# Rounding the fourth gelu bank on VectorE, with a new order of stages in the first layers of an 8-core graph network

## The chip, the cores and the metric

One Trainium2 chip, all 8 of its cores. Each core takes 16 of the 128 graphs (64 nodes, 128 features) and runs the same program on its own data; the cores exchange nothing. The metric is the device time in microseconds of the slowest core. TensorE's granted clock has two levels here, 1.2 and 2.4 GHz; a mean of 1.00 in a stretch is the higher one throughout, 0.50 the lower.

## What is computed

Four layers in a row, each added to x after a layer norm without weights:

```python
x = x + _L0_gnn_ref(_layernorm(x), adj, ...)   # graph attention, elu
x = x + _L0_ffn_ref(_layernorm(x), ...)        # shared + 8 experts, top 2
x = x + _L1_gnn_ref(_layernorm(x), adj, ...)   # graph attention, gelu
x = x + _L1_ffn_ref(_layernorm(x), ...)        # slices, a scan, back to nodes
```

The second one is what the change is about. All nine feed-forward products are computed for every token, and a mask weighs the eight of the experts:

```python
shared = gelu(x @ W1s + b1s) @ W2s + b2s
mask   = ...                                   # top 2 of softmax(x @ Wr)
h      = gelu(einsum('bsd,edf->bsef', x, W1p) + b1p)
priv   = einsum('bsef,efd->bsed', h, W2p) + b2p
return shared + einsum('bsed,bse->bsd', priv, mask)
```

Arithmetic is fp32; the kernel splits the operands of the large products into two bf16 halves (hi and lo) and adds three bf16 products.

## The kernel before

**Tiles.** A core has 1024 tokens, in 8 tiles of 128, two groups of four (512 tokens). A stage of group 1 carries a prime: A6 is of group 0, A6' of group 1. The inputs of the second layer norm, transposed, are h2hi and h2lo (128 features by 512 tokens).

**Two blocks.** The first one runs the first attention (A stages), the nine products for two groups (18 units), and the second attention (C stages). The second block is the last layer (F, X, DT, Z and S stages). In each block a table (FIRST_ORDER, LAST_ORDER) lists for every engine its stages in order; each engine's program is written out in that order, and semaphores between the engines do the rest. An engine executes strictly in order, so a stage that waits holds up all that stands behind it in its row.

**One expert product (unit).** W-e: SyncE loads 512 KB of weights to a stage buffer, VectorE casts them to w_hi (L885), GpSimd subtracts for w_lo (L429). H-e on TensorE: 12 matmuls into four PSUM banks psH[0..3], three for each (L529 to L531), 512 columns each. H-e on ScalarE: two gelus for each bank, one to g_hi in bf16 (L651), one in place in PSUM in fp32 (L652). L-e on VectorE: g_lo = psH - g_hi for each bank (L752). Y-e on TensorE: 48 matmuls (L542 to L544) from g_hi and g_lo to one of two psY banks. T-e on VectorE: multiplies with the mask and adds into X (L768; L761 for the shared product). H of the next unit waits bank by bank for L of the present one; Y waits for all four banks of L and for the T of the unit before.

**The front.** Until the first product can start, a group goes through: layer norm (A1 to A3), scores (A4), softmax, the product with W (A6, L580), the transposes of the probabilities (A7, L587), the attention product (A8, L593), elu (z, ez; L804 to L813), the second layer norm (A9 to A13; L157 writes xh_a), transposes (A14, L600), router scores (A15, L607), h2hi and h2lo (A16; L829, L831). In the waits of this chain TensorE executes dummy products on a tile of zeros: Hot-n (L616, n of them) and Warm-0 to Warm-2 (L621: 4, 5 and 4, each released by a step of the elu and the layer norm). P0-0 is a product of W_x with W_slice for the last layer (L634, L636); it needs small loads (K2 on SyncE) and a centring on GpSimd (L486). P1 to P6 prepare other weights of the last layer: casts, subtractions and loads.

**Order on SyncE.** A6 waits for five small loads, four of which are stage K1.

Of the kernel before, what the change touches and what calls it, by code (L numbers as in the profile page):

```python
# [71 lines left out]
def after(eng, sem, count):  # L72

    if count > 0:
# [12 lines left out]
    "tensor": """Hot-12 Hot-1 Hot-1 K1 A3 A4 Hot-7 A6 A7 A8 Hot-5 Warm-0 P0-0 Warm-1 Warm-2 A14 A15 Hot-2 H-0 A3' H-1 Y-0 H-2 A4'  # L87
        A6' Y-1 A18 A7' A8' A19 H-3 Y-2 H-4 Y-3 H-5 A14' Y-4 A15' H-6 Y-5 H-7 Y-6 H-8 Y-7 H-0' Y-8 A18' H-1' A19' Y-0'
        H-2' Y-1' C3 H-3' C4 H-4' Y-2' H-5' Y-3' C6 Y-4' C8 H-6' Y-5' H-7' Y-6' H-8' C12 Y-7' Y-8'""",
    "scalar": """K0 A3 E6 A6 A7 A10 A14 A15 P5-0 A16 H-0 H-1 A3' H-2 E6' A6' M0 P3-0 A18 A7' P6-0 P5-1 A10' H-3 H-4 P3-1 H-5 A14'  # L90
        P2-0 A15' P4-0 A16' H-6 H-7 H-8 P6-1 H-0' A18' H-1' P5-2 H-2' M0' C3 H-3' H-4' C6 P3-2 C7 H-5' C8 H-6' P5-3 H-7'
        H-8' C12 P6-2 P6-3""",
    "gpsimd": """P1-0 P1-1 P1-2 P1-3 K0 A1 P0-0 P1-4 W-0 A12 A1' W-1 W-2 P1-5 W-3 P5-0 W-4 W-5 A12' P0-1 P6-0 W-6 W-7 W-8 P5-1 C1
        C10 P6-1 P5-2 Z0 P5-3 P0-2 P4-0 P6-2 P6-3""",
    "vector": """K0 A0 A1 A2 A4 K1 A5 A4' W-0 A7 A9 A11 B11 A12 A0' A13 W-1 W-2 A15 A16 A1' P1-0 A17 A2' P1-4 L-0 R-0 W-3 L-1 A5'
        R-1 P1-1 W-4 L-2 A7' A9' M2 W-5 T-0 T-1 A11' P3-0 L-3 B11' A12' T-2 L-4 A13' W-6 W-7 T-3 L-5 C4 A16' A15' T-4
        W-8 L-6 A17' T-5 L-7 T-6 R-0' L-8 R-1' T-7 L-0' T-8 C0 P1-2 L-1' M2' C1 T-0' C2 P1-3 L-2' L-3' P3-1 C5 P2-0 L-4'
        T-1' T-2' C7 T-3' L-5' T-4' C9 C10 L-6' T-5' C11 L-7' T-6' L-8' C12 T-7' T-8'""",
# [878 lines left out]
def last_weights_loads(tsb, m, dram):  # L977
# [36 lines left out]
    "tensor": """Fa-0 Fa-1 Fa-2 Fb-0 C3' C4' Fc-0 Fb-1 Fa-3 Ft-0 C6' Fc-1 Ft-1 C8' Fb-2 Ft-2 Fc-2 Fb-3 C12' Fc-3 Fa-0' DT Fa-1'  # L1014
        X-0 Ft-3 Fa-2' Fb-0' X-1 Fb-1' X-2 Ft-0' Fc-0' X-3 X-4 Ft-1' Fa-3' DA Fb-2' Sm-0 Sx-0 Fc-1' Sx-1 Ft-2' Sm-1 Sx-2
        Sx-3 Sm-2 Fb-3' Z-0 Ft-3' Fc-2' Z-1 Sa-0 Fc-3' Z-2 Sm-3 Sa-1 Sb-0 X-0' Z-3 Sb-1 Sc-0 Sa-2 DT' X-1' Sc-1 Sd-0
        X-2' Se-0 Sb-2 X-3' Sa-3 Sc-2 X-4' Sd-1 DA' Sg-0 Sd-2 Se-1 Sx-0' Sm-0' Sb-3 Sx-1' Sx-2' Sa-0' Sm-1' Sc-3 Z-0'
        Sd-3 Se-2 Sg-1 Se-3 Sg-2 Sa-1' Sx-3' Sg-3 Sm-2' Sb-0' Z-1' Sa-2' Sb-1' Sc-0' Z-2' Sc-1' Sd-0' Sm-3' Sa-3' Sb-2'
        Se-0' Sd-1' Sg-0' Sc-2' Z-3' Sb-3' Se-1' Sd-2' Sc-3' Sg-1' Se-2' Sd-3' Sg-2' Se-3' Sg-3'""",
# [808 lines left out]
```

## Time and profile before

| | us |
|---|---|
| median of 3 runs | 321.15 (320.08 to 321.86) |
| the profiled execution | 323.44 |
| its span, on the slowest core (1) | 321.7 |
| spans of the others | 315.2 to 320.7 |
| first product's first matmul to the last addition, core 0 | 26.05 to 143.3 |

TensorE is busy for 292.2 us of core 1's 321.7 (91%), VectorE for 241.3 (75%), ScalarE for 204.3 (64%), GpSimd for 100.0 (31%). These shares are means over stages with different limits: ScalarE's 64% come from a first half in which it is nearly always busy and a second in which it mostly isn't. To say what a change is worth one has to read the stretch in which it stands, and on the cores that end last.

### The profile page before, as it was taken

Reading aid. Unit: us, or ns where it says so; the run is one execution under the profiler, and the core shown is the slowest. Engines: PE = TensorE matmul, PEld = TensorE weight load, DVE = VectorE, ACT = ScalarE, POOL = GpSimd, SP = SyncE. Lnnn points to the kernel's source line nnn. Section 1 sums busy time; section 2 is a strip of 40 time slices with the busy share of each in tenths; the row PEclk is TensorE's granted clock in tenths of the full one; section 3 lists DMA queues with packets and bytes.
Section 4 is the critical chain, followed back from the end, with each engine's and each line's share of the span. In section 5 each row is a group of like instructions: output and inputs, shape, how many; then the busy total and the mean of one; then the engine's idle time right before and its main releaser. Section 6 shows DMA issues by size and latency. Waiting matters only on the chain.

```text
span 321.7 us, 7453 instructions; the slowest of 8 cores (315.2 to 321.7 us)
## 1 busy us (share of the span) xinstructions
PE 292.2 (91%) x2895; PEld 190.2 (59%) x2895; DVE 241.3 (75%) x624; ACT 204.3 (64%) x367; POOL 100.0 (31%) x113
## 2 busy tenths in 40 slices
...
DMA packets 8618, 12.00 MB, mean 37 GB/s; under 512 B 3771, under 2 KB 5317, under 8 KB 8582
## 3 DMA queue, kind: packets, MB, share of 16 engines
...
## 4 chain that ended last, share of the span: by engine, by line
PE 32%; DVE 12%; issue 4%; POOL 2%; ACT 1%; SPq 1%; DMA 1%; ACTq 0%; POOLq 0%; DVEq 0%
PE bank L1070 6%; PE bank L1072 6%; PE bank L1071 6%; PE bank L1251 2%; PE bank L1294 2%; PE bank L1308 2%; POOL swbd L1435 1%; PE bank L1231 1%; PE bank L1268 1%; PE bank L1200 1%; DVE cv L1565 1%; DVE U L1502 1%; DVE rowmax_d L1468 1%; SPq L1658 1%; PE bank L1135 1%
## 5 line engine op out<-in xcount | busy, mean ns | idle before, releaser
L651 ACT ACTIVATE g_hi<-bank,b 128x512 bf16<-128x512 f32 x72 | 52.0, 722 | 1.8 <-PE bank L531 1.5
L752 DVE TENSOR_TENSOR g_lo<-bank,g_hi 128x512 bf16<-128x512 f32 x72 | 46.2, 682 | 8.0 <-ACT bank L652 7.8
L652 ACT ACTIVATE bank<-bank,b 128x512 f32<-128x512 f32 x72 | 50.4, 700 | 0.0
L542 PE MATMUL bank<-w_hi,g_hi 128*128 128x128 bf16 x288 | 49.2, 219 | 0.5 <-DVE g_lo L752 0.5
L544 PE MATMUL bank<-w_hi,g_lo 128*128 128x128 bf16 x288 | 49.2, 219 | 0.0
L543 PE MATMUL bank<-w_lo,g_hi 128*128 128x128 bf16 x288 | 49.2, 219 | 0.0
L542 PEld LDWEIGHTS bank<-w_hi,g_hi 128*128 128x128 bf16 x288 | 28.2, 98 | 2.2 <-DVE g_lo L752 0.7
L543 PEld LDWEIGHTS bank<-w_lo,g_hi 128*128 128x128 bf16 x288 | 28.2, 98 | 1.5
L529 PE MATMUL bank<-h2hi,w_hi 128*128 128x512 bf16 x72 | 27.4, 380 | 1.7 <-DVE g_lo L752 1.4
L544 PEld LDWEIGHTS bank<-w_hi,g_lo 128*128 128x128 bf16 x288 | 28.2, 98 | 0.0
L531 PE MATMUL bank<-h2hi,w_lo 128*128 128x512 bf16 x72 | 27.3, 379 | 0.0
L530 PE MATMUL bank<-h2lo,w_hi 128*128 128x512 bf16 x72 | 27.3, 379 | 0.0
L1435 POOL TENSOR_TENSOR swbd<-em_d,rden_d 64x512 f32<-64x512 f32 x8 | 12.3, 1543 | 41.2 <-DVE rden_d L1482 41.2
L429 POOL TENSOR_TENSOR w_lo<-w_stage,w_hi 128x1024 bf16<-128x1024 f32 x9 | 19.5, 2171 | 16.4 <-DVE w_hi L885 15.3
L1444 POOL TENSOR_TENSOR xd<-xtok,fd 128x512 f32<-128x512 f32 x8 | 10.0, 1248 | 39.9 <-DVE attT_c L1612 39.9
L1427 POOL TENSOR_TENSOR delta<-diag,dtm 128x512 f32<-128x512 f32 x16 | 18.1, 1152 | 5.2 <-DVE dtm L1545 4.6
L768 DVE SCALAR_TENSOR_TENSOR X<-bank,mask,X 128x128 f32<-128x128 f32 x64 | 17.9, 341 | 1.6 <-PE bank L544 1.3
L1070 PE MATMUL bank<-UT_hi,inw_hi 128*128 128x512 bf16 x40 | 15.2, 380 | 0.0
L1072 PE MATMUL bank<-UT_hi,inw_lo 128*128 128x512 bf16 x40 | 15.2, 379 | 0.0
L1071 PE MATMUL bank<-UT_lo,inw_hi 128*128 128x512 bf16 x40 | 15.2, 379 | 0.0
L1070 PE MATMUL bank<-inw_hi,UT_hi 128*128 128x16 bf16 (+1 forms) x64 | 14.9, 277 | 0.0
L1071 PE MATMUL bank<-inw_lo,UT_hi 128*128 128x16 bf16 (+1 forms) x64 | 14.8, 275 | 0.0
...
## 6 DMA issues: line engine op xcount, KB each, us to landing
...
```

Of the source, the lines that this page charges most:

```text
L529: pe.matmul(psH[k][:], m.w_hi[:, e, f], m.h2hi[:, at], start=True, stop=False)
L530: pe.matmul(psH[k][:], m.w_hi[:, e, f], m.h2lo[:, at], start=False, stop=False)
L531: pe.matmul(psH[k][:], m.w_lo[:, e, f], m.h2hi[:, at], start=False, stop=True).then_inc(c.hidden_ps, 1)
L542: pe.matmul(out, m.g_hi[e % 3][:, k, tok(t)], m.w_hi[:, e, d], start=(k == 0), stop=False)
L543: pe.matmul(out, m.g_hi[e % 3][:, k, tok(t)], m.w_lo[:, e, d], start=False, stop=False)
L544: last = pe.matmul(out, m.g_lo[e % 3][:, k, tok(t)], m.w_hi[:, e, d], start=False, stop=(k == FFC - 1))
L651: act.activation(m.g_hi[e % 3][:, k, :], psH[k][:], ACT.Gelu, bias=bias)
L652: act.activation(psH[k][:], psH[k][:], ACT.Gelu, bias=bias).then_inc(c.gelu, 1)
L752: dve.tensor_tensor(m.g_lo[e % 3][:, k, :], psH[k][:], m.g_hi[e % 3][:, k, :], ALU.subtract).then_inc(p.lo, 1)
L1070: pe.matmul(out, l_hi, r_hi, start=start, stop=False)
L1071: pe.matmul(out, l_hi, r_lo, start=False, stop=False)
L1072: return pe.matmul(out, l_lo, r_hi, start=False, stop=stop)
```

## The change

**1. The fourth bank of every unit.** For bank 3 ScalarE no longer writes g_hi. It only does the gelu in place in PSUM; VectorE then copies the bank to g_hi in bf16, waits for its own copy (semaphore cast), and subtracts. VectorE also waits for the Y of two units before, which read the buffer that it writes.

**2. A new FIRST_ORDER.** The stages are the same ones. Warm-0 to Warm-2 have 5, 7 and 5 dummies instead of 4, 5 and 4.

**3. Keep.** A new stage of the last block: n dummy products on h3hi into bank 5, 24 in all, placed between the first F stages.

```diff
             def Warm(_g, k):
                 pe.wait_ge((s.z, s.x1, s.veps2)[k], 1)
-                for _ in range((4, 5, 4)[k]):
+                for _ in range((5, 7, 5)[k]):
...
                 for k in range(FFC):
                     after(act, c.hidden_ps, FFC * unit + k + 1)
                     bias = m.b1[:, e * FFC + k:e * FFC + k + 1]
-                    act.activation(m.g_hi[e % 3][:, k, :], psH[k][:], ACT.Gelu, bias=bias)
+                    if not cast_on_vector(unit, k):
+                        act.activation(m.g_hi[e % 3][:, k, :], psH[k][:], ACT.Gelu, bias=bias)
                     act.activation(psH[k][:], psH[k][:], ACT.Gelu, bias=bias).then_inc(c.gelu, 1)
...
                     after(dve, c.gelu, FFC * unit + k + 1)
+                    if cast_on_vector(unit, k):
+                        after(dve, u.y_ps, unit - 2)
+                        dve.tensor_copy(m.g_hi[e % 3][:, k, :], psH[k][:]).then_inc(m.cast, 1)
+                        m.casts += 1
+                        dve.wait_ge(m.cast, m.casts)
                     dve.tensor_tensor(m.g_lo[e % 3][:, k, :], psH[k][:], m.g_hi[e % 3][:, k, :],
                                       ALU.subtract).then_inc(p.lo, 1)
...
+            def Keep(_g, n):
+                for _ in range(n):
+                    pe.matmul(bk[5][:], m.h3hi[:, 0:P], m.h3hi[:, 0:GW], start=True, stop=True)
```

cast_on_vector is true for bank 3 and false for the others. The start of the last block's row for TensorE, before and after:

```
Fa-0        Fa-1        Fa-2        Fb-0 C3'        C4' Fc-0 Fb-1 Fa-3        Ft-0 C6' Fc-1 Ft-1 C8'        Fb-2        Ft-2        Fc-2
Fa-0 Keep-4 Fa-1 Keep-5 Fa-2 Keep-2 Fb-0 C3' Keep-2 C4' Fc-0 Fb-1 Fa-3 Keep-1 Ft-0 C6' Fc-1 Ft-1 C8' Keep-3 Fb-2 Keep-4 Ft-2 Keep-3 Fc-2
```

**What moved.** TensorE in the front, before (A3 and A4 of group 0 stand ahead of this; L616 is Hot, L621 Warm, L634 and L636 P0-0, L600 and L607 A14 and A15):

```order
L616 MATMUL bank<-zeros 128x512 x7
L580 MATMUL bank<-W,hT_a 128x128 x4
L587 MATMUL bank<-ident,p_a 128x128 x4
L593 MATMUL bank<-wh_a,attT_a 128x128 x4
L616 MATMUL bank<-zeros 128x512 x5
L621 MATMUL bank<-zeros 128x512 x4
L634 MATMUL bank<-b_slice,end_row 128x512
L636 MATMUL bank<-W_sT,W_x 128x64 x8
L621 MATMUL bank<-zeros 128x512 x9
L600 MATMUL bank<-ident,xh_a 128x128 x4
L607 MATMUL bank<-Wr,hT_a 64x8 x8
```

and after (lines of the changed kernel are five higher):

```order
L585 MATMUL bank<-W,hT_a 128x128 x4
L621 MATMUL bank<-zeros 128x512 x7
L592 MATMUL bank<-ident,p_a 128x128 x4
L598 MATMUL bank<-wh_a,attT_a 128x128 x4
L621 MATMUL bank<-zeros 128x512 x5
L626 MATMUL bank<-zeros 128x512 x17
L605 MATMUL bank<-ident,xh_a 128x128 x4
L612 MATMUL bank<-Wr,hT_a 64x8 x8
```

The product with W stands ahead of the seven dummies, P0-0 is gone from the front, and 17 dummies instead of 13 stand between the attention product and the transposes.

P0-0 is found again behind the second unit's H; this is the end of that H, P0-0, and A4 of group 1:

```order
L534 MATMUL bank<-h2hi,w_hi 128x512
L535 MATMUL bank<-h2lo,w_hi 128x512
L536 MATMUL bank<-h2hi,w_lo 128x512
L639 MATMUL bank<-b_slice,end_row 128x512
L641 MATMUL bank<-W_sT,W_x 128x64 x8
L178 MATMUL bank<-hT_a,wa 64x256 x2
L181 MATMUL bank<-wa,hT_a 64x64 x8
```

The scores of group 1 (L178, L181) and all that stands behind them on TensorE now wait for it.

VectorE around the first unit's subtractions, before (L157 is A2', L866 to L868 the router):

```order
L157 TENSOR_SCALAR xh_a<-X,mv_a,rstd_a 128x128 x4
L936 TENSOR_SCALAR neg_a<-neg_a 128x16
L752 TENSOR_TENSOR g_lo<-bank,g_hi 128x512 x4
L866 TENSOR_REDUCE top<-rw 128x4
L867 TENSOR_TENSOR hit<-rw,top 128x32
L868 TENSOR_TENSOR hit<-hit,rank 128x32
```

and after:

```order
L162 TENSOR_SCALAR xh_a<-X,mv_a,rstd_a 128x128 x4
L896 CAST w_hi<-w_stage 128x1024
L926 TENSOR_SCALAR temp<-temp 128x8
L928 RECIPROCAL itemp<-temp 128x8
L801 TENSOR_SCALAR keep_a<-adj_a 128x256
L763 TENSOR_TENSOR g_lo<-bank,g_hi 128x512 x3
L760 CAST g_hi<-bank 128x512
L763 TENSOR_TENSOR g_lo<-bank,g_hi 128x512
```

A weight cast (W-2), two small operations (P1-0) and the mask of group 1 (A4') now stand between the second group's layer norm and the first g_lo, and the cast of g_hi stands among the subtractions.

GpSimd in the front, before (L486 is P0-0's centring, L447 builds masks, L417 and L421 are layer norms, L429 is W):

```order
L417 TENSOR_TENSOR rstd_a<-veps_a,minus_half 128x4
L486 TENSOR_TENSOR W_x<-W_x,W_x_end 64x8x127
L447 AFFINE_SELECT near_wide<-near_wide 128x64 x4
L429 TENSOR_TENSOR w_lo<-w_stage,w_hi 128x1024
L421 TENSOR_TENSOR rstd_a<-veps_a,minus_half 128x4
L417 TENSOR_TENSOR rstd_a<-veps_a,minus_half 128x4
L429 TENSOR_TENSOR w_lo<-w_stage,w_hi 128x1024 x2
```

and after:

```order
L422 TENSOR_TENSOR rstd_a<-veps_a,minus_half 128x4
L434 TENSOR_TENSOR w_lo<-w_stage,w_hi 128x1024
L426 TENSOR_TENSOR rstd_a<-veps_a,minus_half 128x4
L434 TENSOR_TENSOR w_lo<-w_stage,w_hi 128x1024
L422 TENSOR_TENSOR rstd_a<-veps_a,minus_half 128x4
L434 TENSOR_TENSOR w_lo<-w_stage,w_hi 128x1024
L491 TENSOR_TENSOR W_x<-W_x,W_x_end 64x8x127
```

The three subtractions for the first weights are spread out, one of them ahead of the second group's layer norm, and the centring stands behind them. W-1 waits for the second layer norm of group 0 (xh_a of A13), W-2 for the first of group 1, as before.

SyncE issues K1 ahead of the first weights (W-0) instead of behind them, and the loads of the last layer's weights (P6-0, P1-0, P6-1, P0-0) ahead of W-3.

## Rows read from the trace of the kernel before

**Rows 1.** Spans of cores 0, 1 and 6.

```profile
core 0: 315.2 us, clock 1.000
...
core 1: 321.7 us, clock 0.968
...
core 6: 320.7 us, clock 0.962
```

**Rows 2.** Stretches, core 0: length, busy PE, PEld, DVE, ACT, POOL; clock; DMA; GB/s.

```profile
50.00:80.00 30.00, 28.52 (x322) 20.17 (x323) 27.74 (x70) 29.45 (x51) 14.59 (x8) 1.00 0.27 89
80.00:110.00 30.00, 29.63 (x303) 20.02 (x302) 24.88 (x70) 28.59 (x51) 1.01 (x1) 1.00 0.01 2
...
26.00:142.00 116.00, 109.44 (x1213) 79.38 (x1212) 97.13 (x262) 113.11 (x202) 40.16 (x31) 1.00 0.19 60
```

**Rows 3.** Costliest groups, core 1: busy us, mean ns, idle before and its releaser.

```profile
L752 DVE TENSOR_TENSOR g_lo<-bank,g_hi 128x512 bf16<-128x512 f32 x72 | 46.2, 682 | 8.0 <-ACT bank L652 7.8
...
L529 PE MATMUL bank<-h2hi,w_hi 128*128 128x512 bf16 x72 | 27.4, 380 | 1.7 <-DVE g_lo L752 1.4
```

**Rows 4.** Timeline, core 0: start, duration, engine, line; idle before in brackets.

```profile
123.25 0.69 ACT L651 ACTIVATE g_hi<-bank,b 128x512 bf16<-128x512 f32 x1
123.83 0.65 ACT L652 ACTIVATE bank<-bank,b 128x512 f32<-128x512 f32 x1
...
126.46 2.48 DVE L752 TENSOR_TENSOR g_lo<-bank,g_hi 128x512 bf16<-128x512 f32 x4
...
24.84 0.43 DVE L829 CAST h2hi<-hT_a 128x512 bf16<-128x512 f32 x1 [0.16 <-ACT hT_a L698]
25.30 0.69 DVE L831 TENSOR_TENSOR h2lo<-hT_a,h2hi 128x512 bf16<-128x512 f32 x1
```

**Rows 5.** Timeline, core 1, the front on TensorE, and xh_a on VectorE.

```profile
13.18 1.13 PE L580 MATMUL bank<-W,hT_a 128*128 128x128 f32 x8 [1.40 <-DMA W<-in_L_gnn_W]
...
17.02 2.08 PE L593 MATMUL bank<-wh_a,attT_a 128*128 128x128 f32 x8 [0.86 <-ACT attT_a L688]
...
25.41 3.72 PE L621 MATMUL bank<-zeros 128*128 128x512 bf16 x9
28.97 0.60 PE L600 MATMUL bank<-ident,xh_a 128*128 128x128 f32 x4
...
25.12 1.11 DVE L157 TENSOR_SCALAR xh_a<-X,mv_a,rstd_a 128x128 f32<-128x128 f32 x4 [0.35 <-POOL rstd_a L421]
```

**Rows 6.** Timeline, core 6, the same places: copy, layer norm, transposes.

```profile
14.74 0.59 ACT L673 COPY wh_a<-bank 128x512 f32<-128x512 f32 x1 [0.91 <-PE bank L580]
...
24.14 1.12 DVE L157 TENSOR_SCALAR xh_a<-X,mv_a,rstd_a 128x128 f32<-128x128 f32 x4 [0.36 <-POOL rstd_a L421]
...
26.19 1.00 PE L600 MATMUL bank<-ident,xh_a 128*128 128x128 f32 x4
```

**Rows 7.** Two stretches of core 1, columns as in rows 2.

```profile
15.00:20.00 5.00, 4.07 (x15) 2.98 (x16) 0.77 (x2) 0.76 (x2) 4.01 (x6) 0.50 0.17 65
...
180.00:185.00 5.00, 4.67 (x36) 2.15 (x36) 3.23 (x6) 1.64 (x3) 0.00 (x0) 0.50 0.01 3
```

**Rows 8.** Timeline, core 0: P0-0 on TensorE.

```profile
17.89 1.12 PE L634 MATMUL bank<-b_slice,end_row 1*128 1x512 f32 x2
18.94 2.00 PE L636 MATMUL bank<-W_sT,W_x 64*128 64x64 f32 x16
```

**Rows 9.** Timeline, core 0: TensorE's longest wait among the products.

```profile
30.90 0.66 PE L568 MATMUL bank<-ident,xh_a 128*128 128x128 f32 x4 [2.08 <-DVE xh_a L157]
```

**Rows 10.** Timeline, core 0: GpSimd's subtraction and VectorE's layer norm, at once.

```profile
27.87 2.12 POOL L429 TENSOR_TENSOR w_lo<-w_stage,w_hi 128x1024 bf16<-128x1024 f32 x1
...
28.01 2.83 DVE L157 TENSOR_SCALAR xh_a<-X,mv_a,rstd_a 128x128 f32<-128x128 f32 x4 [0.40 <-POOL rstd_a L417]
```

**Rows 11.** Timelines, core 0, then core 1: VectorE's last addition of a product.

```profile
142.17 1.13 DVE L768 SCALAR_TENSOR_TENSOR X<-bank,mask,X 128x128 f32<-128x128 f32 x4 [1.32 <-PE bank L544]
...
147.60 1.13 DVE L768 SCALAR_TENSOR_TENSOR X<-bank,mask,X 128x128 f32<-128x128 f32 x4 [1.32 <-PE bank L544]
```

More of the change, by code:

```diff
@@ L86 @@
 FIRST_ORDER = {
[L87 to L98, printed above, removed]
@@ L99 @@
-    "sync": """K0 W-0 K1 K2 W-1 K3 W-2 P5-0 P0-0 W-3 P6-0 P6-1 P5-1 W-4 P1-0 W-5 W-6 W-7 W-8 P5-2 P6-2 P5-3 P7-0 P1-1 P6-3""",
+    "tensor": """Hot-12 K1 Hot-1 Hot-1 A3 A4 A6 Hot-7 A7 A8 Hot-5 Warm-0 Warm-1 Warm-2 A14 A15 Hot-2 H-0 A3' H-1 P0-0 A4' H-2 Y-0
+        A6' A18 A7' A19 A8' H-3 Y-1 Y-2 H-4 Y-3 H-5 A14' Y-4 A15' H-6 Y-5 H-7 Y-6 H-8 Y-7 H-0' Y-8 A18' H-1' A19' Y-0'
+        H-2' Y-1' H-3' Y-2' C3 H-4' C4 Y-3' H-5' C6 Y-4' H-6' C8 H-7' Y-5' H-8' Y-6' C12 Y-7' Y-8'""",
+    "scalar": """K0 A3 E6 A6 A7 A10 A14 A15 A16 H-0 A3' H-1 H-2 E6' A6' M0 A18 A7' P2-0 P6-0 A10' H-3 P5-0 H-4 H-5 A14' P5-1 P3-0
+        A15' H-6 A16' H-7 H-8 P3-1 P5-2 H-0' P6-1 A18' H-1' M0' P4-0 H-2' H-3' C3 H-4' C6 H-5' C7 H-6' C8 H-7' P3-2 H-8'
+        P5-3 C12 P6-2 P6-3""",
@@ new lines @@
+    "gpsimd": """P1-0 P1-1 P1-2 P1-3 K0 A1 W-0 A12 W-1 A1' W-2 P0-0 P0-2 P1-4 P1-5 W-3 W-4 A12' P0-1 W-5 W-6 P5-0 W-7 W-8 P6-0
+        P6-1 P5-1 C1 P5-2 C10 Z0 P5-3 P4-0 P6-2 P6-3""",
+    "vector": """K0 A0 A1 A2 A4 K1 A5 W-0 A7 A9 W-1 A11 B11 A12 A13 A0' A15 A16 A1' A17 A2' W-2 P1-0 A4' L-0 P1-4 C4 R-0 L-1 P1-1
+        A5' R-1 W-3 W-4 L-2 A7' M2 A9' T-0 A11' B11' W-5 A12' L-3 T-1 A13' W-6 L-4 T-2 T-3 W-7 L-5 A16' T-4 W-8 L-6 A15'
+        A17' P3-0 T-5 L-7 R-0' L-8 T-6 R-1' L-0' T-7 T-8 P3-1 L-1' M2' C0 C1 L-2' T-0' C2 L-3' T-1' T-2' C5 L-4' P1-2
+        P1-3 T-3' C7 L-5' T-4' L-6' C9 L-7' C10 T-5' C11 L-8' T-6' T-7' C12 P2-0 T-8'""",
@@ L100, with cast_on_vector @@
+    "sync": """K0 K1 W-0 W-1 K2 K3 W-2 P6-0 P1-0 P6-1 P0-0 W-3 W-4 P5-0 P5-1 W-5 W-6 W-7 W-8 P5-2 P5-3 P6-2 P7-0 P1-1 P6-3""",
 }
 POOL_BUILDS = 6
+def cast_on_vector(unit, k):
+    return k == FFC - 1 and True
 def in_order(order, stages):
@@ L1013 @@
 LAST_ORDER = {
[L1014 to L1019, printed above, removed]
+    "tensor": """Fa-0 Keep-4 Fa-1 Keep-5 Fa-2 Keep-2 Fb-0 C3' Keep-2 C4' Fc-0 Fb-1 Fa-3 Keep-1 Ft-0 C6' Fc-1 Ft-1 C8' Keep-3 Fb-2 Keep-4 Ft-2 Keep-3 Fc-2 Fb-3 C12' Fc-3 Fa-0' DT Fa-1' X-0 Ft-3 Fa-2' Fb-0' X-1 Fb-1' X-2 Ft-0' Fc-0' X-3 X-4 Ft-1' Fa-3' DA Fb-2' Sm-0 Sx-0 Fc-1' Sx-1 Ft-2' Sm-1 Sx-2 Sx-3 Sm-2 Fb-3' Z-0 Ft-3' Fc-2' Z-1 Sa-0 Fc-3' Z-2 Sm-3 Sa-1 Sb-0 X-0' Z-3 Sb-1 Sc-0 Sa-2 DT' X-1' Sc-1 Sd-0 X-2' Se-0 Sb-2 X-3' Sa-3 Sc-2 X-4' Sd-1 DA' Sg-0 Sd-2 Se-1 Sx-0' Sm-0' Sb-3 Sx-1' Sx-2' Sa-0' Sm-1' Sc-3 Z-0' Sd-3 Se-2 Sg-1 Se-3 Sg-2 Sa-1' Sx-3' Sg-3 Sm-2' Sb-0' Z-1' Sa-2' Sb-1' Sc-0' Z-2' Sc-1' Sd-0' Sm-3' Sa-3' Sb-2' Se-0' Sd-1' Sg-0' Sc-2' Z-3' Sb-3' Se-1' Sd-2' Sc-3' Sg-1' Se-2' Sd-3' Sg-2' Se-3' Sg-3'""",
     "scalar": """Fa-0 Fe-0 Fe-1 Fa-1 C3' Fa-2 Fc-0 Fe-2 C6' Fa-3 Ft-0 C7' Fe-3 Ft-1 Fc-1 C8' Ft-2 Fc-2 C12' Fc-3 Fa-0' Fe-0' DT
@@ L1310, in Sg @@
                 last.then_inc(s.fin_ps, 1)
-            stages = dict(Fa=Fa, Fb=Fb, Fc=Fc, Ft=Ft, DT=DT, X=Xc, DA=DA, Z=Z, Sx=Sx, Sm=Sm, Sa=Sa, Sb=Sb, Sc=Sc, Sd=Sd, Se=Se,
+            stages = dict(Keep=Keep, Fa=Fa, Fb=Fb, Fc=Fc, Ft=Ft, DT=DT, X=Xc, DA=DA, Z=Z, Sx=Sx, Sm=Sm, Sa=Sa, Sb=Sb, Sc=Sc, Sd=Sd, Se=Se,
                           Sg=Sg)
```

1 line of the change is left out of this document (added).

## Prediction

> **What bounds the kernel now.** I read the view of all cores first [rows 1]. The time is that of the slowest core, and the cores do the same work on different graphs: core 0 ends after 315.2 us, core 1 after 321.7 and core 6 after 320.7. So the change has to shorten core 1 and core 6, and what it does to core 0 counts only if it is also done there. Their clocks are the lowest of the eight.
>
> Then I asked where core 1 falls behind. Its last addition of an expert product starts at 147.60, core 0's at 142.17 [rows 11]: 5.4 of the 6.5 us are lost by then, and 1.1 behind it (321.7-147.6 = 174.1 against 315.2-142.2 = 173.0). In the front of core 1 three things show [rows 5]: the product with W waits 1.40 us for a transfer; the eight L593 products take 2.08 us, in a stretch at a granted clock of 0.50, which is the 1.2 GHz level [rows 7]; and xh_a is ready at 25.12+1.11 = 26.23 while its transposes (L600) start only at 28.97, since TensorE still works through dummy products (nine in 3.72 us, from 25.41). On core 6 the copy of wh_a waits 0.91 us in the same place, and the transposes start at 26.19 where xh_a was there at 24.14+1.12 = 25.26 [rows 6].
>
> Between the front and 142 the eighteen expert products run. The table by stretch [rows 2] has for core 0, in 116.0 us, 109.44 us of TensorE, 113.11 of ScalarE and 97.13 of VectorE at full clock. ScalarE is the fullest and TensorE has 6.6 us left; 2.08 us of that are one wait for the second group's xh_a [rows 9], and on core 1 the first matmuls of the banks (L529) sat idle for 1.7 us, 1.4 of it behind g_lo [rows 3]. VectorE's L752 sat idle for 8.0 us, 7.8 of it behind ScalarE's second gelu: ScalarE sets the pace. In 50 to 80, however, VectorE already has 27.74 of 30 us [rows 2].
>
> **The change part by part.**
>
> *The cast.* ScalarE loses 18 gelus. Two that follow each other start 0.58 apart [rows 4], so 18x0.58 = 10.4 us leave ScalarE, and it drops to about 103 of 116. VectorE gets 18 casts and after each a wait for its own result. No cast from PSUM to bf16 on VectorE stands in the trace. The nearest rows: L752 reads the same bank at 0.68 each (0.60 from start to start, 2.48 for four); the cast h2hi from SBUF takes 0.43, and the dependent subtraction starts 25.30-24.84 = 0.46 later, so a wait on its own result costs 0.03 behind the end [rows 4]. The bounds are 0.46 and 0.68+0.03 = 0.71 a product; I take 0.71, since L752 has the source that decides, and 18x0.71 = 12.8 us (8.3 at the lower bound). The Trainium skill, "VectorE: DVE Perf Modes", § "Why PSUM operands drop a tier", says that an fp32 operand in PSUM holds the engine at its plain rate, which speaks against this cast. The rows bear it out as far as they go (0.68 with PSUM against 0.43 without), and by it the cost is the upper bound. The same page, § "The DRAIN you can't avoid", says that a semaphore behind each VectorE operation costs nothing extra; by that the sum would be 18x0.60 = 10.8 us. The row disagrees: four L752 without a wait go at 0.60, the waited pair only after its full duration.
>
> VectorE then has 97.1+12.8 = 109.9 us, TensorE 109.4 and more below, ScalarE 102.7. Latency of a product's end: ScalarE is done 0.58 earlier and VectorE 0.71 later, a net of 0.13, hidden under the other product that TensorE runs meanwhile. The added wait for the Y of two products back is one that ScalarE's H already waits for, so nothing is queued behind it. What the change can win are the waits of L529, 1.7 us in sum, since they end when ScalarE's last gelu has come through VectorE: I count -1.7 (none of it if VectorE falls behind, which is rival 2).
>
> *The W_slice product (P0-0) moves.* On core 0 it lies in the front from 17.89 to 20.94, 3.0 us [rows 8], in TensorE's wait for the layer norm, where it is free. Now it stands between the second product and the scores of the second group, and TensorE has 9 matmuls more in its fullest stretch: +3.0. Below this it costs nothing if it falls into a wait; the 2.08 us wait [rows 9] stands ahead of it, not at it. GpSimd's centring for it is moved behind W-2, and so behind the second group's xh_a (28.01+1.12 at the earliest on core 0 [rows 10]) and a subtraction of 2.12; by then TensorE is in the second product, and a wait there is part of what I leave open.
>
> *The front.* SyncE issues the four small loads that A6 counts (K1) ahead of the first 512 KB of expert weights; A6 comes before the seven dummies. On core 1 that takes away up to 1.4, and the wait is gone if W was held up by the weights. Without the wait, L593 need not fall into the half clock: -1.0, half of 2.08. The transposes can start up to 28.97-26.23 = 2.7 earlier: P0-0's 3.0 us are gone from there, and four more dummies at the pace of core 1 (3.72/9 = 0.41) put 1.6 back, so it is between 1.4 and 2.7; I take -1.6. Sum -4.0 on core 1 (bounds -1.4 for the transfer's wait alone, and -5.1), and -0.9-0.9 = -1.8 on core 6; core 0 has neither wait.
>
> *Collisions.* While GpSimd subtracts 128x1024 (2.12 us), a VectorE operation on SBUF alone stands still: on core 0 L157 took 2.83 us [rows 10], where it takes 1.11 with GpSimd idle [rows 5]. The Trainium skill, "SBUF — State Buffer", § "Who interferes with whom", calls the pair of ports that both use an exclusive lock, and the row agrees. New places: W-1 on GpSimd is now released with xh_a and still runs when VectorE wants to cast h2hi: of its 2.12 us the transposes (up to 1.00 [rows 6]) and the copy behind them cover about 1.4 (an estimate), and +0.7 stay on every core's front; and W-2 starts behind VectorE's cast of it and meets the masks that now stand ahead of the first g_lo, +1.1 net of the 1.7 that the L157 of the second group gets back (2.12+0.7 for the casts and masks against 1.7).
>
> *Moved preparation steps* (P1 to P6 on ScalarE, VectorE and SyncE) issue the same work earlier or later, and I count nothing: ScalarE's casts of weights among them hide in the 10.4 us that it is given; without that cover one such cast lies whole on its path. SyncE's loads are the same ones, those of the large weights moved ahead of W-3; they come between products that are still being computed, and the DMA engines are busy for 0.01 to 0.27 of the stretches from 50 on [rows 2].
>
> *Dummies in the last phase (Keep).* 24 matmuls of 512 columns stand in TensorE's waits. They are there to hold the clock where core 1 had 0.50 [rows 7]. If they do, core 1 gets back its 1.1; core 0, at full clock, gets nothing and loses nothing as long as they fit.
>
> **The sum.** The products' stretch: +3.0-1.7+1.1 = +2.4. Core 1: 321.7-4.0+0.7+2.4-1.1 = 319.7. Core 6: 320.7-1.8+0.7+2.4 = 322.0, less 1.1 as an estimate for its clock: it ran at a mean of 0.962 [rows 1], the lowest of all, and the cause of part of that, TensorE's waits early in the products, is filled by P0-0: 320.9. Core 6 is then the slowest, 0.8 below 321.7. The profiled execution took 323.44, 1.7 beyond its span and 2.3 above the median of 321.15; 0.8 off the median is **320.3**, with a range of its own from 318.5 to 322.
>
> **The rivals.**
>
> 1. TensorE becomes the only bound: the products' waits close, P0-0 lies in them, and the stretch is TensorE's 109.4+3.0 plus the 2.1 us wait for xh_a, 114.5 in place of 116.0 [rows 2, 9], that is -1.5 instead of +2.4. Core 6 then ends at 317.0, 4.7 below 321.7: 316.4. For it speaks that ScalarE, the fullest engine, gets 10 us of room; against it, that VectorE is left with 6.
>
> 2. Slower: VectorE becomes the bound. In 50 to 80 five products fall: 27.74+5x0.71 = 31.3 us of work in 30. At the 92% that it reaches there today this is 33.9 us, +3.9; in 80 to 110 by the same rule (24.88+3.6)/0.92 = 30.8, +0.8. The stretch grows by 4.7+1.1 = 5.8 and P0-0 hides under it. Core 6 at 324.3: 323.7. It decides from three casts on in that stretch (2.26 us of idle time over 0.71); it does not come if the new order takes other work of VectorE out of it.
>
> 3. The front is not freed: the wait for W and the half clock stay where they are, since another transfer takes its place. Core 1 gets back no more than 1.0, core 6 nothing: 320.7+0.7+2.4-1.1 = 322.7, core 1 the same: 322.1.
>
> **How the numbers follow.** A measurement of this kernel can tell about 0.5% from no change, which is 319.5 to 322.8. My forecast has a chance of 0.42 (0.15 of it below 319.5, 0.27 within); rival 1 has 0.26 (faster); rival 2 0.20 (0.17 slower, 0.03 within); rival 3 0.12 (0.06 within, 0.06 slower). Together: faster 0.41, within 0.36, slower 0.23. The range reaches from rival 1 to rival 2, 316.2 to 323.8, which leaves some 0.18 outside. It takes in the cast at 0.46 (VectorE 105.4 us, towards rival 1) and both ends of the front.
>
> **What would show it.** The cast's rows at 0.68 and its subtraction right behind; ScalarE at about 103 us in the products' stretch; waits for g_lo gone at TensorE, or larger, with the cast as the last releaser (rival 2, with VectorE over 93% in a stretch of 30 us); P0-0 with no idle time ahead of it and the stretch 2 to 3 us longer on core 0; on core 1 the product with W without a wait and the transposes L600 near 26 instead of 28.97; the clock in 175 to 185 at 1.00 on all cores. The prediction is wrong if core 0's stretch gets shorter, or if the slow cores' clocks fall in other places than before.

## The result, and the profile after

The changed kernel takes 325.76 us in the median, against 321.22 before: the ratio is 1.013 (95% interval 1.009 to 1.018), and 1.014 (1.010 to 1.018) in a second measurement. One of its four runs was in the slow state (354.12 us) and is left out of the ratio; the other three took 324.5 to 325.8. The forecast was 320.3 us, with a range up to 323.8.

Spans of the changed kernel by core (before: [rows 1]):

```profile
core 0: 322.1 us, clock 0.983
core 1: 322.3 us, clock 0.978
...
core 5: 323.9 us, clock 0.972
core 6: 322.8 us, clock 0.973
```

The cores now lie within 3.3 us (320.6 to 323.9, before 315.2 to 321.7). Cores 1 and 6 gained nothing, and the six that had ended early now end as late. Core 0 lost 6.9 us. Three marks of its timelines tell where, here of the changed kernel: its first H, the fourth product's first gelu in PSUM, the last addition.

```profile
26.69 0.39 PE L534 MATMUL bank<-h2hi,w_hi 128*128 128x512 bf16 x1 [0.78 <-DVE h2lo L842]
...
57.88 0.65 ACT L658 ACTIVATE bank<-bank,b 128x512 f32<-128x512 f32 x1
...
147.74 1.13 DVE L779 SCALAR_TENSOR_TENSOR X<-bank,mask,X 128x128 f32<-128x128 f32 x4 [0.41 <-PE bank L549]
```

In the kernel before the first two were these, and the last addition started at 142.17 [rows 11]:

```profile
26.05 0.39 PE L529 MATMUL bank<-h2hi,w_hi 128*128 128x512 bf16 x1
...
52.72 0.65 ACT L652 ACTIVATE bank<-bank,b 128x512 f32<-128x512 f32 x1
```

So the front costs 0.6 us, the first three products 31.2 instead of 26.7, the rest of the products 91.0 instead of 90.6, and what follows the last addition 173.2 instead of 171.9. The sum is 0.64+4.52+0.41+1.33 = 6.9 us. The new order has also moved one Y, 2.65 us of TensorE, out of the first three products into the rest: without that the rest would have gained 2.2, and the first three would have lost 7.2. The largest term lies in the first three products. TensorE there, core 0 of the changed kernel:

```profile
29.81 0.65 PE L573 MATMUL bank<-ident,xh_a 128*128 128x128 f32 x4 [0.36 <-DVE xh_a L162]
33.45 0.38 PE L534 MATMUL bank<-h2hi,w_hi 128*128 128x512 bf16 x1 [2.99 <-DVE g_lo L763]
...
35.15 0.63 PE L535 MATMUL bank<-h2lo,w_hi 128*128 128x512 bf16 x1
...
38.82 2.00 PE L641 MATMUL bank<-W_sT,W_x 64*128 64x64 f32 x16
...
43.19 0.63 PE L534 MATMUL bank<-h2hi,w_hi 128*128 128x512 bf16 x1
```

The wait for xh_a [rows 9] is down from 2.08 to 0.36, and right behind it stands a new one of 2.99 for the first g_lo. From 34.7 on a matmul of 512 columns takes 0.63 instead of 0.38: the granted clock has fallen, behind the wait. It comes back at 38.2 and falls again at 41.6, behind P0-0 (37.42 to 40.82), so the third product's H at 43 runs at the lower level too. The table by stretch, columns as in [rows 2]:

```profile
34.80:38.10 3.30, 3.30 (x8) 1.14 (x7) 3.06 (x12) 3.30 (x7) 3.22 (x10) 0.50 0.97 230
38.20:41.50 3.30, 3.30 (x32) 2.46 (x32) 3.27 (x6) 0.22 (x1) 0.33 (x4) 1.00 0.67 259
41.60:44.90 3.30, 2.97 (x16) 1.25 (x14) 2.75 (x14) 1.42 (x3) 0.00 (x0) 0.50 0.00 0
```

The same stretch on VectorE, then on GpSimd:

```profile
24.71 1.19 DVE L840 CAST h2hi<-hT_a 128x512 bf16<-128x512 f32 x1 [0.59 <-ACT hT_a L704]
...
28.64 1.12 DVE L162 TENSOR_SCALAR xh_a<-X,mv_a,rstd_a 128x128 f32<-128x128 f32 x4 [0.67 <-POOL rstd_a L422]
...
30.59 2.12 DVE L801 TENSOR_SCALAR keep_a<-adj_a 128x256 f32<-128x256 int32 x1
32.63 1.87 DVE L763 TENSOR_TENSOR g_lo<-bank,g_hi 128x512 bf16<-128x512 f32 x3
34.42 0.68 DVE L760 CAST g_hi<-bank 128x512 bf16<-128x512 f32 x1
35.13 0.69 DVE L763 TENSOR_TENSOR g_lo<-bank,g_hi 128x512 bf16<-128x512 f32 x1
```

```profile
30.44 2.12 POOL L434 TENSOR_TENSOR w_lo<-w_stage,w_hi 128x1024 bf16<-128x1024 f32 x1 [1.91 <-DVE w_hi L896]
```

The mask (L801) takes 2.12 us, as long as GpSimd's subtraction beside it; at 0.24, which it takes in e1 below, L763 could start near 30.8 and not at 32.63. The costliest groups of the page (core 5; columns as in [rows 3]) tell that ScalarE no longer sets the pace:

```profile
L763 DVE TENSOR_TENSOR g_lo<-bank,g_hi 128x512 bf16<-128x512 f32 x72 | 47.2, 685 | 3.8 <-ACT bank L658 3.0
...
L657 ACT ACTIVATE g_hi<-bank,b 128x512 bf16<-128x512 f32 x54 | 37.9, 701 | 11.4 <-PE bank L536 11.2
L534 PE MATMUL bank<-h2hi,w_hi 128*128 128x512 bf16 x72 | 28.4, 394 | 4.6 <-DVE g_lo L763 3.8
```

VectorE's wait for ScalarE is 3.8 instead of 8.0 [rows 3], ScalarE waits 11.2 us for TensorE, and TensorE's wait for g_lo has not vanished but grown from 1.4 (core 1 before) to 3.8.

### The profile page after: what moved, and what is told of

The parts are those of the page before. It is cut to its first block, busy times and chain, and to the rows that moved or that the text cites. A ratio compares the mean times of both kernels' runs of the same rounds, so it can differ in the third digit from the quotient of the medians.

```text
span 323.9 us, 7523 instructions; the slowest of 8 cores (320.6 to 323.9 us)
## 1 busy us (share of the span) xinstructions
PE 297.7 (92%) x2923; PEld 192.0 (59%) x2923; DVE 253.1 (78%) x642; ACT 194.6 (60%) x349; POOL 100.0 (31%) x113
## 4 chain that ended last, share of the span: by engine, by line
PE 32%; DVE 12%; issue 4%; POOL 2%; ACT 1%; SPq 1%; DMA 1%; ACTq 0%; POOLq 0%; DVEq 0%
PE bank L1076 6%; PE bank L1077 6%; PE bank L1078 6%; PE bank L1262 2%; PE bank L1305 2%; PE bank L1319 2%; POOL swbd L1446 1%; PE bank L1242 1%; PE bank L1279 1%; PE bank L1211 1%; DVE cv L1576 1%; DVE U L1513 1%; DVE rowmax_d L1479 1%; SPq L1669 1%; PE bank L1141 1%
## 5 line engine op out<-in xcount | busy, mean ns | idle before, releaser
L763 DVE TENSOR_TENSOR g_lo<-bank,g_hi 128x512 bf16<-128x512 f32 x72 | 47.2, 685 | 3.8 <-ACT bank L658 3.0
L658 ACT ACTIVATE bank<-bank,b 128x512 f32<-128x512 f32 x72 | 47.0, 683 | 0.0
L657 ACT ACTIVATE g_hi<-bank,b 128x512 bf16<-128x512 f32 x54 | 37.9, 701 | 11.4 <-PE bank L536 11.2
L534 PE MATMUL bank<-h2hi,w_hi 128*128 128x512 bf16 x72 | 28.4, 394 | 4.6 <-DVE g_lo L763 3.8
L547 PEld LDWEIGHTS bank<-w_hi,g_hi 128*128 128x128 bf16 x288 | 28.2, 98 | 1.5
L548 PEld LDWEIGHTS bank<-w_lo,g_hi 128*128 128x128 bf16 x288 | 28.2, 98 | 1.3
L536 PE MATMUL bank<-h2hi,w_lo 128*128 128x512 bf16 x72 | 28.3, 393 | 0.0
L535 PE MATMUL bank<-h2lo,w_hi 128*128 128x512 bf16 x72 | 28.2, 392 | 0.0
L549 PEld LDWEIGHTS bank<-w_hi,g_lo 128*128 128x128 bf16 x288 | 28.2, 98 | 0.0
L534 PEld LDWEIGHTS bank<-h2hi,w_hi 128*128 128x128 bf16 x72 | 7.3, 101 | 15.5 <-DVE g_lo L763 6.1
```

The source lines that it names most:

```text
L534: pe.matmul(psH[k][:], m.w_hi[:, e, f], m.h2hi[:, at], start=True, stop=False)
L535: pe.matmul(psH[k][:], m.w_hi[:, e, f], m.h2lo[:, at], start=False, stop=False)
L536: pe.matmul(psH[k][:], m.w_lo[:, e, f], m.h2hi[:, at], start=False, stop=True).then_inc(c.hidden_ps, 1)
L547: pe.matmul(out, m.g_hi[e % 3][:, k, tok(t)], m.w_hi[:, e, d], start=(k == 0), stop=False)
L548: pe.matmul(out, m.g_hi[e % 3][:, k, tok(t)], m.w_lo[:, e, d], start=False, stop=False)
L549: last = pe.matmul(out, m.g_lo[e % 3][:, k, tok(t)], m.w_hi[:, e, d], start=False, stop=(k == FFC - 1))
```

## The experiments

The first three products are measured from the first H to the fourth product's first gelu in PSUM, the rest from there to the end of the last addition, and "behind" from there to the end of the core: for each kernel the least and the greatest of its eight cores, from the starts and ends in the timelines of its profiled execution. The ratio comes from all its runs. Before, e6, e7 and e8 have the old order of stages; the others have one Y less in the first three products and one more in the rest, so between the two orders it is the sum of both that compares.

| kernel | ratio (95% interval) | first three | rest | behind |
|---|---|---|---|---|
| before | 1 | 26.6 to 28.3 | 90.6 to 91.4 | 171.8 to 173.0 |
| the change | 1.013 (1.009 to 1.018) | 30.0 to 31.8 | 91.0 to 92.5 | 172.6 to 173.2 |
| e1 first g_lo earlier | 1.013 (1.009 to 1.017) | 28.3 to 29.7 | 91.0 to 92.1 | 171.9 to 173.3 |
| e2 P0-0 in the front | 1.018 (1.016 to 1.021) | 27.2 to 31.7 | 91.0 to 92.7 | 171.8 to 172.7 |
| e3 no Keep | 1.019 (1.015 to 1.023) | 29.7 to 31.8 | 91.0 to 92.3 | 172.0 to 174.4 |
| e4 rounding on ScalarE | 1.022 (1.019 to 1.025) | 30.1 to 31.8 | 92.8 to 94.7 | 172.1 to 173.7 |
| e5 the change again | 1.014 (1.010 to 1.018) | 29.8 to 31.6 | 91.0 to 92.1 | 172.5 to 173.1 |
| e6 before + rounding | 1.0065 (1.004 to 1.009) | 26.4 to 27.6 | 93.3 to 93.6 | 171.8 to 171.9 |
| e7 before + K1, A6 | 1.000 (0.998 to 1.003) | 26.4 to 27.1 | 90.6 to 91.3 | 171.8 to 172.2 |
| e8 before + Keep | 1.001 (0.999 to 1.004) | 26.6 to 27.2 | 90.6 to 91.4 | 171.8 to 172.7 |
| e9 = e1 and e2 | 1.001 (0.998 to 1.004) | 25.8 to 26.6 | 91.0 to 92.5 | 171.8 to 172.7 |
| e10 wait filled | 1.012 (1.007 to 1.016) | 29.3 to 31.4 | 91.0 to 92.5 | 171.8 to 172.7 |
| e11 = e9, filled, no Keep | 1.006 (1.003 to 1.009) | 25.8 to 26.7 | 91.0 to 92.1 | 172.0 to 175.5 |
| e12 = e1, P0-0 as dummies | 1.004 (1.002 to 1.006) | 27.5 to 28.4 | 91.0 to 92.6 | 171.8 to 172.7 |
| e13 = e9, W-1 later | 1.004 (1.001 to 1.007) | 27.3 to 28.2 | 91.0 to 92.2 | 171.9 to 173.2 |

**e1: the first g_lo ahead of the mask.**

```diff
-A17 A2' W-2 P1-0 A4' L-0 P1-4
+A17 A2' W-2 L-0 P1-0 A4' P1-4
```

> The changed kernel, with the first product's g_lo (L-0) ahead of the two small operations and the mask of group 1 (P1-0, A4') on VectorE; only this row is altered. Theory A (the mask, held up by GpSimd's subtraction, makes the first g_lo late; TensorE then waits 2.99 us ahead of the second product on core 0 and works at the lower clock from 34.7 to 44.5): the wait shrinks to about 1, the clock in 35 to 45 is at 1.00, the third H starts some 4 us earlier, and the time is 4 us under the changed kernel's 325.7, near 321.5. Theory B (it is the moved product P0-0 that costs): no more than 1.8 us, 324, with the clock in 35 to 45 as low as now.

Theory A was half right. The first three products are some 2 us shorter, and the mask itself takes 0.24 us:

```profile
36.43 0.24 DVE L801 TENSOR_SCALAR keep_a<-adj_a 128x256 f32<-128x256 int32 x1
```

But the clock still falls on every core between 35 and 55, on five of them in 35 to 45, and the ratio stays where it was, in the measurement's width. The late g_lo is a cause, not the cause.

**e2: P0-0 back in the front.**

```diff
-Warm-0 Warm-1 ... H-1 P0-0 A4'            # TensorE
+Warm-0 P0-0 Warm-1 ... H-1 A4'
-K0 A1 W-0 A12 W-1 A1' W-2 P0-0 P0-2       # GpSimd
+K0 A1 P0-0 W-0 A12 W-1 A1' W-2 P0-2
-K0 K1 W-0 W-1 K2                          # SyncE
+K0 K1 W-0 K2 W-1
```

> The changed kernel, with P0-0 back between the dummies of the front on TensorE, its centring back ahead of W-0 on GpSimd and its loads ahead of W-1 on SyncE. Theory B (the moved product costs): 3.4 us less, near 322.3, and the wait ahead of the second product is what it was. Theory A (the late first g_lo and the clock behind it): the wait of 3 us and the low clock stay, and what is gained is the 3 us of P0-0 at most, less if the product only filled a wait for the scores' mask: 322.5 to 325. The clock in 35 to 45 decides: low under A, under B at 1.00.

Neither time came: the ratio is 1.018, if anything above the change (the intervals overlap). Theory A's marks did come. TensorE's wait for the first g_lo is 2.98 us or more on every core, and the clock falls during or behind it on seven of the eight, between 32 and 42, though P0-0 is no longer there. On the four cores where the first three products take 27.2 to 28.0 the product's 3 us are gone. On three of the others (2, 5 and 6) the collision has grown; core 2, VectorE and then TensorE:

```profile
31.61 3.89 DVE L801 TENSOR_SCALAR keep_a<-adj_a 128x256 f32<-128x256 int32 x1
```

```profile
36.25 0.58 PE L534 MATMUL bank<-h2hi,w_hi 128*128 128x512 bf16 x1 [4.76 <-DVE g_lo L763]
```

With the centring taken from behind W-2, two memsets of 0.96 us move up to it on GpSimd, and on these cores the mask stands still through all three. TensorE waits 4.76 us, and the clock in 35 to 40 is 0.50 on core 2.

**e3: no Keep products.** All 24 are taken out of the last block's row.

> The changed kernel without the 24 Keep products of the last layer. All eight cores of the changed kernel show a granted clock of 0.57 to 0.82 in 180 to 185, where before only cores 1 and 6 fell below 1.00 in 175 to 185. Theory K (the Keep products move that fall to every core and so cost 0.8 us or more): the stretch behind the last product gets back to 171.9 to 172.2 us on most cores, and the time is about 0.8 under 325.7. Rival (Keep is what it was meant to be and holds the clock from 150 to 180): more cores fall in 150 to 175, the stretch stays at 172.6 to 173.2, and the time does not change or rises by up to 1.

Theory K had the part behind the products right on six of the eight cores (172.0 to 172.3), but not the time. Without Keep the clock falls earlier on seven cores (first in 155 to 160), two cores need 173.2 and 174.4 behind the products, and the ratio is 1.019 instead of 1.013. The intervals overlap, so a loss is likely but not shown; a gain did not come.

**e4: the rounding back on ScalarE,** with cast_on_vector false for all banks.

> The changed kernel with the fourth bank's rounding back on ScalarE; order, dummies and Keep stay. Theory A (TensorE sets the pace of the products, and the rounding's place is worth what TensorE waited for g_lo, 1 to 2 us): the time rises by 0 to 1.7, to 325.7 to 327.4. Rival V (the 12.8 us more on VectorE make it the bound): the time falls by 2 or more, to under 323.7. The stretch from the third product on decides it: 95 us on core 0 now.

Theory A had the direction: in this order the move is worth having. Where the clock stayed up the rest of the products takes 92.8 instead of 91.0, which is 1.8 us, at the edge of what A allows; by the ratio, 1.022 against 1.013, it is some 2.8 us (the two were measured on different chips).

**e5: the change again, beside e6 to e8.**

> The changed kernel itself, unaltered, beside the three below on one chip. If the ratio of the first measurement holds, 1.013 with 1.009 to 1.018, the others can be set against it; a ratio near 1.00 or above 1.02 would say that two chips differ by as much as the edits.

1.014, so the ratios of different chips can be set side by side to about 0.4%.

**e6: the rounding alone, in the old order.**

```diff
-                    act.activation(m.g_hi[e % 3][:, k, :], psH[k][:], ACT.Gelu, bias=bias)
+                    if k != FFC - 1:
+                        act.activation(m.g_hi[e % 3][:, k, :], psH[k][:], ACT.Gelu, bias=bias)
...
+                    if k == FFC - 1:
+                        after(dve, u.y_ps, unit - 2)
+                        dve.tensor_copy(m.g_hi[e % 3][:, k, :], psH[k][:]).then_inc(m.cast, 1)
+                        m.casts += 1
+                        dve.wait_ge(m.cast, m.casts)
```

> The kernel before with only the fourth bank's rounding moved to VectorE. Theory A (TensorE and ScalarE share the bound, so the move is worth what TensorE waited for g_lo): 0 to 1.7 us faster, ratio 0.995 to 1.000. Rival V (VectorE becomes the bound in 50 to 80): 3 us slower or more, ratio 1.01. With ScalarE's busy time in 26 to 142 of core 0 near 103 us in both.

Rival V is nearer: 1.0065, a loss of 2.1 us, and all of it behind the third product, 93.3 instead of 90.6. The table by stretch for core 1, and the group of L529 on the page (core 3):

```profile
50.00:80.00 30.00, 27.62 (x294) 18.44 (x293) 28.36 (x72) 26.66 (x45) 14.58 (x8) 1.00 0.27 84
...
26.00:142.00 116.00, 108.68 (x1181) 76.47 (x1178) 105.33 (x277) 101.98 (x182) 38.62 (x29) 1.00 0.20 60
```

```profile
L529 PE MATMUL bank<-h2hi,w_hi 128*128 128x512 bf16 x72 | 27.4, 381 | 3.7 <-DVE g_lo L758 3.2
```

VectorE reaches 28.36 of 30 us in 50 to 80, and TensorE's wait for g_lo is 3.2 instead of 1.4. So the same edit costs 2.7 us of the products' rest in the old order of stages and gives 1.8 in the new one (e4). It is not that VectorE has less to do there: behind the third product it is busy for 84.9 us on core 0 of both e6 and the changed kernel. But H waits 1.6 us for g_lo in that stretch of the changed kernel, and 3.2 in e6. Which of the moved stages makes this difference was not tested.

**e7: K1 ahead of W-0 and A6 ahead of the dummies, alone.**

```diff
-A3 A4 Hot-7 A6 A7          # TensorE
+A3 A4 A6 Hot-7 A7
-K0 W-0 K1 K2               # SyncE
+K0 K1 W-0 K2
```

> The kernel before with only the front's two moves: K1 ahead of W-0 on SyncE, and A6 ahead of the seven dummies on TensorE. Theory F (the slow cores are late because W's group of loads stands behind 512 KB of weights): the first products start at 26 to 28 on all cores (26.1 to 31.4 before), and the slowest core is 2 to 4 us earlier: ratio 0.988 to 0.994. Rival (the lower clock in 15 to 30 holds the slow cores whatever is loaded first): starts still spread by 3 us or more, ratio 0.998 to 1.003.

In the profiled execution the first products start at 26.2 to 28.8, as theory F has it. But the time is the same (0.998 to 1.003): the profiled execution of the kernel before, with a start at 31.4 on core 1, was 2.3 us above its own median, so the median seems to have had little of this to lose.

**e8: Keep alone.** The 24 products, in the old kernel.

> The kernel before with only the 24 Keep products. Theory K (they move the fall of the clock to 180 to 185, onto every core): the stretch behind the last product is 172.6 to 173.2 us on all cores, where it was 171.8 to 172.2 on seven, ratio 1.000 to 1.003. Rival (they hold the clock): it is 171.8 to 172 on all cores, ratio 0.996 to 0.999.

Undecided: four cores need some 171.8 us behind the products, the other four 172.5 to 172.7. The effect on the time is below 0.4% if there is one.

**e9: e1 and e2 together.**

> The changed kernel with both repairs at once: the first g_lo ahead of P1-0 and A4' on VectorE, and P0-0 with its centring and loads back in the front. Theory A+B (the late g_lo and P0-0 together are what the first three products lost): from the first H to the fourth product's first gelu 26 to 27 us on undisturbed cores, as before the change (26.7), against 30.0 to 31.6 in the changed kernel; the rest of the products stays at 91.0; ratio 1.000 to 1.006. Theory C (the clock's falls among the products are what costs, and they come whatever TensorE waits for): some cores keep 29 or more, and the ratio stays at 1.010 or above.

Theory A+B held. Neither repair alone brought the ratio down, both together gain the whole 1.3%. The two parts of the products add up to 116.7 to 118.5 us, before to 117.2 to 119.5. The clock in 30 to 45 is 1.00 on all cores but one (core 6, 0.61 in 30 to 35). Each of the two alone still left a place where it falls: e1 around P0-0, e2 at the wait. TensorE's waits ahead of the second and the third product are now, on core 0:

```profile
31.01 0.38 PE L534 MATMUL bank<-h2hi,w_hi 128*128 128x512 bf16 x1 [0.64 <-DVE g_lo L763]
...
37.19 0.38 PE L534 MATMUL bank<-h2hi,w_hi 128*128 128x512 bf16 x1 [1.23 <-DVE g_lo L763]
```

**e10: the wait filled with dummies.** Fill-14 stands behind A3' on TensorE: 14 products on zeros into the bank that P0-0 writes next.

> The changed kernel with 14 dummy products on the tile of zeros behind A3', that is in TensorE's wait of 3 us ahead of the second product; nothing else is altered, and the late g_lo stays late. Theory C' (the wait of 3 us itself brings the lower clock in 35 to 50): the clock stays at 1.00 there on most cores, and the first H to the fourth product's first gelu takes 28 to 29 us instead of 30.0 to 31.6; ratio 1.004 to 1.009. Rival (the clock falls for what came earlier, or dummies don't hold it): the clock in 35 to 55 falls as in the changed kernel; ratio 1.012 to 1.016.

Theory C' fell as to the time: no gain to speak of. The clock no longer falls between 33 and 38 on any core, but on five it falls in 38 to 46. On core 1 it is at 0.98 and 1.00 in 30 to 40, through the dummies and the second product, and at 0.66 in 40 to 45, right behind P0-0. That pointed to P0-0 itself.

**e11: all repairs.** e9 with Fill-4 behind A3' and without Keep.

> Both repairs, four dummy products in what is left of the wait ahead of the second product, and no Keep products. If the late g_lo, P0-0, the clock behind the wait and Keep are all that the change lost, the stretch of the products is 117 us and the one behind it 172, and the ratio is 0.994 to 1.001. If the order of the other stages costs too, it stays above 1.004.

The ratio, 1.006, lies where the second case of the expectation has it, but the loss is in another place. The products are as in e9; behind them three of the cores need 174.4 or 175.5; core 3:

```profile
155.00:160.00 5.00, 4.33 (x46) 3.31 (x44) 3.49 (x10) 1.07 (x2) 1.54 (x1) 0.50 0.02 5
160.00:165.00 5.00, 5.00 (x48) 3.56 (x47) 4.04 (x12) 2.87 (x11) 0.00 (x0) 0.65 0.00 0
...
175.00:180.00 5.00, 4.67 (x43) 3.40 (x43) 3.50 (x11) 1.28 (x3) 0.77 (x1) 0.50 0.00 0
```

Against e9 it is 0.5% slower, as e3 was against the change. This points to Keep being worth about that in the new order; each difference is about as large as its interval, and e11 has the four dummies besides.

**e12: dummies in P0-0's place,** on top of e1. This kernel leaves out the weights of the slices, so its results are not those of the others.

```diff
-                pe.matmul(bC[:], m.end_row[:], m.b_slice[:], start=True, stop=False)
-                for h in range(HEADS):
-                    last = pe.matmul(bC[:, h * HP:(h + 1) * HP], m.W_x[:, h, :], m.W_sT[:], start=False,
+                for h in range(14):
+                    last = pe.matmul(bC[:], m.zeros[:, 0:P], m.zeros[:], start=True, stop=True)
```

> The changed kernel with the first g_lo ahead of P1-0 and A4' (the first repair alone, ratio 1.0128 with the real P0-0), and in the place of P0-0's 18 fp32 matmuls stand 14 bf16 dummies of 512 columns, about as long (14 x 0.215 = 3.0 us); the weights of the slices are therefore not computed. Theory S (three more microseconds of TensorE work in this place cost, whatever they are, by their length): from the first H to the fourth product's first gelu 28.3 to 28.6 us where the clock stays up, the clock falls in 35 to 55 as with the real P0-0, ratio 1.010 to 1.013. Theory P (the clock falls because of what P0-0 is, fp32 on 64 rows, not for the time it takes): no core below 1.00 in 35 to 45, the stretch 28.3 on all, ratio 1.006 to 1.009.

Theory P, and more than it asked for: no core is below 1.00 in 35 to 45. Core 4 of e1 first, then core 4 of e12, in the same place:

```profile
35.11 1.12 PE L639 MATMUL bank<-b_slice,end_row 1*128 1x512 f32 x2
36.16 2.00 PE L641 MATMUL bank<-W_sT,W_x 64*128 64x64 f32 x16
...
39.63 0.63 PE L535 MATMUL bank<-h2lo,w_hi 128*128 128x512 bf16 x1
```

```profile
35.20 3.19 PE L640 MATMUL bank<-zeros 128*128 128x512 bf16 x14
...
39.92 0.38 PE L536 MATMUL bank<-h2hi,w_lo 128*128 128x512 bf16 x1
```

Same place, about the same length (3.05 and 3.19 us), and behind P0-0 a matmul takes 0.63, behind the dummies 0.38. The table by stretch, core 4 of e1:

```profile
35.00:39.00 4.00, 4.00 (x39) 2.92 (x38) 3.79 (x12) 2.38 (x5) 3.76 (x13) 1.00 0.92 261
39.00:42.30 3.30, 3.30 (x16) 1.25 (x12) 3.27 (x7) 1.53 (x3) 0.00 (x0) 0.50 0.49 198
```

**e13: W-1 after h2lo,** on top of e9.

```diff
                 if e == 1:
-                    pool.wait_ge(s.normed2, 1)
+                    pool.wait_ge(s.h2lo, 1)
```

> Both repairs (ratio 1.0007 before), and GpSimd's subtraction W-1 waits for h2lo of group 0 instead of xh_a, so that it no longer stands still VectorE's cast h2hi (1.19 us in the changed kernel, 0.43 before). Expected by the collision: h2hi takes 0.43 again, the first H starts 0.7 earlier, and the second group's layer norm, whose square root stands behind W-1 on GpSimd, comes 1.2 later, which VectorE's wait ahead of the first g_lo hides in part: ratio 0.997 to 1.002, a tie with the kernel before or slightly faster. If the later layer norm moves the transposes A3' behind 31.5 us, it is lost again: 1.002 to 1.006.

Lost again, in another row. h2hi is back at 0.43, but the subtraction now meets the second group's variance; core 4:

```profile
25.39 0.43 DVE L840 CAST h2hi<-hT_a 128x512 bf16<-128x512 f32 x1 [0.59 <-ACT hT_a L704]
...
27.19 1.69 DVE L156 TENSOR_SCALAR veps_a<-mv_a 128x4 f32<-128x4 f32 x1
```

An operation of 0.17 us takes 1.69, xh_a is 1.5 later, and the first three products take 27.3 instead of 25.8. GpSimd's 2.12 us have to lie somewhere. None of the versions tried beats the kernel before.

## Why the prediction was wrong, step by step

The sign was wrong, and two steps failed. One is the sum of the products' stretch: +2.4 us forecast, +3.7 to +6.1 measured on the eight cores (core 0 from 117.2 to 122.2, core 1 from 117.3 to 123.4). In it the mask was priced too low, the gain from the waits for g_lo did not come, and the falls of the clock had no term. The other is the gain of the front, which two cores of one execution had and the median did not. By the terms:

- **P0-0, +3.0.** What its move costs is near that, 2.6 to 3.2 us (e1 against e9, by the least and the greatest core), but it is made up otherwise, and that the size came out is luck. Dummies of the same length in its place cost 1.7 to 1.8 (e12 against e9), since part of their time falls into a wait for g_lo ahead of the third product, which is 1.23 us on core 0 of e9 and gone in e12. The other 0.8 to 1.3 us are the lower clock during and behind P0-0, for which the sum had nothing.
- **The mask ahead of the first g_lo, +1.1.** The collision was named with its place, and it came: 2.12 us for an operation of 0.24. The price was too low: e1 takes 1.7 to 2.1 us off the first three products. On core 0 its first g_lo starts at 30.34 instead of 32.63. What was missed is that the collision opens a wait of 2.99 us at TensorE and that the clock falls behind it (e2 shows this without P0-0).
- **The waits for g_lo, -1.7.** They did not go; they grew to 3.8, by the one ahead of the second product. Behind the third product they are much as before. With the wait and P0-0 repaired (e9) the products' stretch on core 0 is 116.8 us against 117.2 before: 0.4 is what the rounding and the new order together brought of the 1.7. What the rounding is worth in the new order is 1.8 us all the same (e4): with it ScalarE is busy for 80.2 us of the rest, without it for 88.4 (core 0). In the old order it costs 2.7 (e6), and rival 2's sign is there, VectorE over 93% of a stretch (28.36 of 30) with larger waits for g_lo. The changed kernel has that much of VectorE too (28.23 of 30 us in 55 to 85 on core 0, as its products run some 5 us later), yet its rest is 91.0. So a share of 93% alone does not make VectorE the bound.
- **The cast, 0.71 each.** Right: 0.68, and the subtraction starts 0.71 later (34.42 to 35.13). From 26.7 to 148 on core 0 VectorE is busy for 109.4 us and ScalarE for 103.4; the forecast had 109.9 and 102.7. The Trainium skill, "VectorE: DVE Perf Modes", § "The DRAIN you can't avoid", says that a semaphore behind each operation costs nothing extra; by that, as an estimate, the subtraction would start 0.60 later, as in the row without waits, and the trace disagrees with it again.
- **The front, -4.0 on core 1 and -1.8 on core 6.** Measured on these two: first H at 26.3 instead of 31.4 and at 26.3 instead of 29.1, -5.1 and -2.8, more than forecast even with the 0.7 for h2hi in it. On core 1 the products' +6.1 ate it up. But core 5 went from 26.9 to 29.3 at a clock of 0.50 in 10 to 15, and e7, the same two moves alone, leaves the median as it was. The rows of two slow cores of an execution 2.3 us above the median were taken as something that the median kernel would get back. With no gain here and +2.4 in the products the forecast itself would have been slower. Rival 3 had no gain from the front either, but for another reason: there the wait for W stayed, and here it is gone on both cores.
- **h2hi, +0.7.** Right: 1.19 instead of 0.43, and the first H on core 0 0.6 later.
- **Keep, -1.1 on core 1.** The part behind the products is 0.4 shorter on core 1 and 0.5 to 1.4 longer on the others: the clock falls on all eight in 175 to 190, where the prediction wanted it at 1.00. Without Keep it seems to have been worse (e3, e11).

Of the two signs that the prediction names for being wrong, one came: the clocks fall in other places than before, in 34 to 46 on seven cores (before, on core 6 alone).
